# Gated vision-language block on eight cores: four skip additions moved behind the convolution, row statistics shared by three engines, one tile of values projected early, bf16 totals in the search

### What does this kernel compute?

```python
# x, ctx: (8, 256, 512); each core returns one batch element's rows
x = x + tanh(g_xattn[0]) * long_conv(layernorm(x), k, bias, ctx, ctx)   # causal convolution of v*x2, plus skip, times x1
x = x + tanh(g_ffn[0]) * experts(layernorm(x))      # softmax over 16 experts of all 2048 tokens,
                                                    # top 128 tokens of each expert, gated sum
x = x + tanh(g_xattn[1]) * attention(layernorm(x), ctx)   # 16 heads; keys, queries, values, weights rounded to integers
x = x + tanh(g_ffn[1]) * (layernorm(x) @ ternary(weight).T + bias)

# inside long_conv
kv = v[..., :, None, :] * x2[..., None, :, :]
y = irfft(rfft(kv) * rfft(k)) + kv * skip
out = einsum('bhijl,bhil->bhjl', y, x1)

# inside attention
kv = ctx @ Wkv + bkv                                # all 2048 context rows: keys and values
v = fake_quant(v, over all 2048 rows)
```

### Which lines change?

The additions of the last four skip terms (POOL) move from the end of the set-up block to the end of POOL's work in the convolution. PE projects the first tile of values after the last group of the convolution, inside the second block; values, keys and all that follows them come two beats earlier against MIX, ROUTE and the search. The statistics of the odd tiles in MIX are no longer made by DVE's bn_stats: the addition gives the row's sum, POOL makes the mean of it, ACT the sum of squares around the mean. The total of each search step is a matmul of bf16 operands instead of fp32 ones; counts are written as bf16. The splitting of the keys' bias (POOL) and one small copy (DVE) change places.

```diff
+BEHIND = 1
@@ set-up, vector
-            nc.vector.tensor_copy(m.bits_f[:, :, 0], m.bits[:, 0:STEPS, 0]).then_inc(consts_ready, 1)
@@ set-up, gpsimd
             for g in range(GROUPS):
-                for t in range(GROUP * g, GROUP * (g + 1)):
-                    skip_add(t)
+                if g + 1 < GROUPS:
+                    for t in range(GROUP * g, GROUP * (g + 1)):
+                        skip_add(t)
@@ convolution, gpsimd, after the last group
+            for n, t in enumerate(m.last_tiles):
+                nc.gpsimd.tensor_tensor(m.x[:, t, :], m.x[:, t, :], m.skip_stage[:, n, :], ALU.add)
@@ convolution, tensor, after the last group
+            pe.wait_ge(m.w_kv_loaded, 16)
+            pe.wait_ge(gated, NG - 1)
+            for t in range(BEHIND):
+                for n in range(NC):
+                    last = nc.tensor.matmul(m.psum[:, 2 + t, :], by_tile(m.cT)[:, n, t, :], m.w_kv[:, n, D:2 * D], start=(n == 0), stop=(n == NC - 1))
+                last.then_inc(m.values_done, 1)
@@ third block
-    VALUE_BEATS, BEATS = 2 * NT, 4 * NT
+    VALUE_BEATS, BEATS = 2 * (NT - BEHIND), 2 * (2 * NT - BEHIND)
@@ gpsimd
+        def mean(r):
+            pool.wait_ge(mix_added, r + 1)
+            nc.gpsimd.tensor_scalar(m.stats[:, r, 1:2], m.stats[:, r, 0:1], -1.0 / D, None, ALU.mult).then_inc(means_ready, 1)
+            nc.gpsimd.tensor_scalar(m.mean_var[:, r, 0:1], m.stats[:, r, 0:1], 1.0 / D, None, ALU.mult).then_inc(means_ready, 1)
@@
-        split_bias(m.k_bias_given, m.k_bias_rest, m.k_bias_parts, k_bias_loaded, k_bias_step)
         for b in range(END):
+            if b in MIX:
+                mean(PER * b + 1)
...
+            if b == ROUTE.start + 2:
+                split_bias(m.k_bias_given, m.k_bias_rest, m.k_bias_parts, k_bias_loaded, k_bias_step)
@@ tensor
-            nc.tensor.matmul(TOTAL, m.same_expert[:], m.count[:, 8:11], start=True, stop=True).then_inc(total_done, 1)
+            nc.tensor.matmul(TOTAL, m.same_expert16[:], m.reaching[:], start=True, stop=True).then_inc(total_done, 1)
@@
-                project(b // 2, b % 2)
+                project(b // 2 + BEHIND, b % 2)
@@ vector
             nc.vector.scalar_tensor_tensor(m.x[:, r, :], TURNED[r % TURNS], m.gates[:, 0:1], m.x[:, r, :],
-                                           ALU.mult, ALU.add).then_inc(mix_added, 1)
+                                           ALU.mult, ALU.add, accum_out=m.stats[:, r, 0:1] if r % 2 else None).then_inc(mix_added, 1)
@@
-                    if r:
+                    if r % 2:
                         moments(r - 1)
@@
-            for r in tiles:
+            for r in tiles[::2]:
                 nc.vector.bn_aggr(m.mean_var[:, r, :], m.stats[:, r, :]).then_inc(norm_stats, 1)
-            dve.wait_ge(norm_stats, tiles.stop + counted + len(tiles))
+            dve.wait_ge(squares_done, tiles.stop // 2)
+            nc.vector.tensor_scalar(m.mean_var[:, by_squares, 1], m.stats[:, by_squares, 2], 1.0 / D, None, ALU.mult).then_inc(norm_stats, 1)
@@ scalar
+        def squares(r):
+            act.wait_ge(means_ready, r + 1)
+            if r > 1:
+                act.wait_ge(squares_done, r // 2)
+            nc.scalar.activation(m.squares, m.x[:, r, :], ACT.Square, bias=m.stats[:, r, 1:2], accum_out=m.stats[:, r, 2:3]).then_inc(squares_done, 1)
@@
+                if b:
+                    squares(PER * b - 1)
+                if b == MIX.stop - 1:
+                    squares(NT - 1)
```

More of the change, by code:

```diff
@@ L88, in allocate @@
     m.same_expert = sb("same_expert", [P, P])
+    m.same_expert16 = sb("same_expert16", [P, P], BF16)
+    m.reaching = sb("reaching", [P, 3], BF16)
     m.tile_of = sb("tile_of", [P, NT // 2])
@@ L123, in allocate @@
     m.v_rounded = ctx.enter_context(nc.semaphore("v_rounded"))
+    m.values_done = ctx.enter_context(nc.semaphore("values_done"))
     m.experts_taken = ctx.enter_context(nc.semaphore("experts_taken"))
@@ L222, in allocate_later @@
     m.k_bias_parts = [keys[0:3, at:at + 256].bitcast(BF16) for at in (6656, 6912, 7168)]
+    m.squares = keys[:, 7424:7936]
     m.raw, m.quant = (keys[:, at:at + NC * D].rearrange("p (c n) -> p c n", c=NC) for at in (2048, 4096))
@@ L262, in load_and_transpose @@
     TILES = [*range(0, NT, NQ), *range(1, NT, NQ)]
+    m.last_tiles = TILES[-GROUP:]
     def tiles_of(g):
@@ L717, in mix_route_and_project @@
     keys_done = sem("keys_done")
-    values_done = sem("values_done")
+    values_done = m.values_done
     keys_scaled = sem("keys_scaled")
@@ L727, in mix_route_and_project @@
     keysT_done = sem("keysT_done")
+    means_ready = sem("mixed_means_ready")
+    squares_done = sem("mixed_squares_done")
     magnitudes_ready = sem("magnitudes_ready")
@@ L771, in mix_route_and_project @@
     WEIGH = COUNT + 4
-    REACH = range(3, VALUE_BEATS + 3, 2)
-    RANGE = REACH[-1]
+    RANGE = VALUE_BEATS + 1
     SCALED_HERE = [1, 3, 5]
@@ L800, in steps_at, with reached_at @@
         return [step] if rest == 0 and 0 <= step < STEPS else []
+    def reached_at(b):
+        return range(BEHIND + 1) if b == 3 else [(b - 3) // 2 + BEHIND] if b % 2 and 3 < b <= RANGE else ()
     def keys_of(t):
@@ L890, in split @@
             nc.gpsimd.tensor_tensor(parts[:, :, 2, :], k, parts[:, :, 1, :], ALU.subtract).then_inc(k_rest, 1)
-        split_bias(m.k_bias_given, m.k_bias_rest, m.k_bias_parts, k_bias_loaded, k_bias_step)
         for b in range(END):
+            if b in MIX:
+                mean(PER * b + 1)
             if b == MIX.stop - 2:
-                deviations(slice(0, EARLY), 2 * EARLY + 2)
+                deviations(slice(0, EARLY), EARLY + 3)
             if b == MIX.stop - 1:
-                deviations(slice(EARLY, NT), 2 * NT + 2)
+                deviations(slice(EARLY, NT), NT + 4)
+            if b == ROUTE.start + 2:
+                split_bias(m.k_bias_given, m.k_bias_rest, m.k_bias_parts, k_bias_loaded, k_bias_step)
             if b == SOFTMAX:
@@ L918, in project @@
             for c in (2 * half, 2 * half + 1):
-                for step in steps_at(2 * n + half, c % 2):
+                for step in steps_at(2 * (n - BEHIND) + half, c % 2):
                     total(step)
@@ L1103, in aggregate @@
         def aggregate(tiles, counted):
-            dve.wait_ge(norm_stats, tiles.stop + counted)
-            for r in tiles:
+            by_squares = slice(tiles.start + 1, tiles.stop, 2)
+            dve.wait_ge(norm_stats, tiles.stop // 2 + counted)
+            for r in tiles[::2]:
                 nc.vector.bn_aggr(m.mean_var[:, r, :], m.stats[:, r, :]).then_inc(norm_stats, 1)
-            dve.wait_ge(norm_stats, tiles.stop + counted + len(tiles))
+            dve.wait_ge(squares_done, tiles.stop // 2)
+            nc.vector.tensor_scalar(m.mean_var[:, by_squares, 1], m.stats[:, by_squares, 2], 1.0 / D, None, ALU.mult).then_inc(norm_stats, 1)
+            dve.wait_ge(norm_stats, tiles.stop // 2 + counted + len(tiles) // 2 + 1)
             nc.vector.tensor_scalar(m.var_eps[:, tiles.start:tiles.stop], m.mean_var[:, tiles.start:tiles.stop, 1],
@@ L1150, in count @@
                 nc.vector.tensor_scalar(reaching.rearrange("p a k -> p (a k)"), st, cands[:, step % 2, j:j + 1], None, ALU.is_ge, ALU.add,
-                                        accum_out=m.count[:, 8 + j:9 + j]).then_inc(count_ready, 1)
+                                        accum_out=m.reaching[:, j:j + 1]).then_inc(count_ready, 1)
         def decide(step):
@@ L1290, in vector @@
         nc.vector.memset(m.v_top[:], 0.0).then_inc(v_step, 1)
+        nc.vector.tensor_copy(m.bits_f[:, :, 0], m.bits[:, 0:STEPS, 0])
+        nc.vector.tensor_copy(m.same_expert16[:], m.same_expert[:])
         nc.vector.tensor_copy(m.cand[:, 0, :], m.bits[:, 0, :]).then_inc(cand_ready, 1)
@@ L1303, in vector @@
                 if b == MIX.stop - 1:
-                    moments(NT - 1)
-                    aggregate(range(EARLY, NT), EARLY + 1)
+                    aggregate(range(EARLY, NT), EARLY // 2 + 2)
             if b in ROUTE:
@@ L1325, in vector @@
                 step()
+            if b == 1:
+                for t in range(BEHIND):
+                    take_values(t)
             if b % 2 == 0 and 2 <= b <= VALUE_BEATS:
-                take_values(b // 2 - 1)
-            if b in REACH:
-                reach(REACH.index(b))
+                take_values(b // 2 - 1 + BEHIND)
+            for t in reached_at(b):
+                reach(t)
             if b == RANGE + 3:
@@ L1407, in scalar @@
                 nc.scalar.copy(m.expert_rows[r], EXPERTS[:, r, :]).then_inc(m.experts_taken, 1)
-            if b + 1 in REACH:
-                take_magnitudes(REACH.index(b + 1))
+            for t in reached_at(b + 1):
+                take_magnitudes(t)
             if b == RANGE + 6:
```

### Where does the old version spend its time?

The page is one execution under the profiler, slowest core; times in us unless marked ns, Lnnn a source line. Parts: engine busy times, 40 slices in busy tenths (PEclk is TensorE's granted clock), DMA queues, the critical chain, the costliest instruction groups (busy, mean ns, idle before and its releaser), DMA issues.

```text
span 619.9 us, 8640 instructions; the slowest of 8 cores (609.5 to 619.9 us)
## 1 busy us (share of the span) xinstructions
PE 556.2 (90%) x3297; PEld 380.0 (61%) x3297; DVE 533.0 (86%) x793; ACT 260.9 (42%) x292; POOL 259.8 (42%) x167
## 2 busy tenths in 40 slices
PE   1676899999999999997989999998999879888998
PEld 1453687887877888885657734444454445566665
DVE  2699599999998999999797379999798899899993
ACT  2755222232222322230423211114556658898981
POOL 1378986665675666740220100027577730300300
PEclk9898799999999999999899989998999979998999
DMA  6844069879897889881300700000000100000000
GB/s 195 261 136 108 1 85 139 122 99 122 105 108 105 86 111 90 99 84 24 85 1 2 187 1 1 1 0 2 0 1 1 69 0 2 2 3 1 2 19 18
DMA packets 24098, 38.37 MB, mean 62 GB/s; under 512 B 3605, under 2 KB 8469, under 8 KB 24058
## 3 DMA queue, kind: packets, MB, share of 16 engines
q1 hardware_dynamic: 24058, 37.83, 37.4%
HBM read 37.14 MB, written 0.69 MB: 61 GB/s over the span
## 4 chain that ended last, share of the span: by engine, by line
PE 29%; DVE 18%; issue 4%; ACT 1%; POOL 0%; DVEq 0%; ACTq 0%
PE psum L921 11%; DVE sb_work L1761 6%; PE psum L1610 2%; PE psum L1575 2%; PE psum L979 2%; PE psum L1564 2%; PE psum L948 2%; DVE sb_x L1095 1%; DVE sb_choice L1150 1%; PE psum L972 1%; DVE sb_stats L1101 1%; PE psum L1003 1%; PE psum L1593 1%; DVE sb_work L1241 1%; PE psum L1662 1%
## 5 line engine op out<-in xcount | busy, mean ns | idle before, releaser
L582 POOL TENSOR_TENSOR sb_region_c<-sb_region_a,sb_region_b 128x2048 f32<-128x2048 f32 x31 | 116.2, 3749 | 53.9 <-DVE sb_kv_low L639 53.3
L622 PE MATMUL psum<-sb_kv_high,sb_windows_high 128*128 128x512 f32 x320 | 126.2, 394 | 8.5 <-PEq L293 5.4
L921 PE MATMUL psum<-sb_region_d,sb_region_b 128*128 128x512 f32 x256 | 127.1, 622 | 3.3 <-DVE sb_work L1241 3.3
L571 ACT CAST sb_kv_high<-sb_region_c 128x2048 fp32r<-128x2048 f32 x31 | 59.1, 1908 | 161.5 <-PE psum L622 150.6
L622 PE MATMUL psum<-sb_kv_high,sb_windows_low 128*128 128x512 f32 x320 | 125.6, 392 | 0.0
L622 PE MATMUL psum<-sb_kv_low,sb_windows_high 128*128 128x512 f32 x320 | 125.5, 392 | 0.0
L1761 DVE TENSOR_SCALAR_CACHE_REDUCE sb_work<-psum,sb_small 128x1024 f32<-128x1024 f32 x64 | 79.7, 1276 | 1.9 <-PE psum L1564 1.5
L639 DVE TENSOR_TENSOR sb_kv_low<-sb_region_c,sb_kv_high 128x1792 fp32r<-128x1792 f32 x31 | 74.1, 2389 | 7.2 <-ACT sb_kv_high L571 7.2
L664 DVE TENSOR_TENSOR sb_region_c<-psum,sb_turned_ctx 128x2048 f32<-128x2048 f32 x31 | 71.0, 2292 | 6.7 <-PE psum L622 4.3
L622 PEld LDWEIGHTS psum<-sb_kv_high,sb_windows_high 128*128 128x128 f32 x320 | 60.7, 190 | 24.1 <-issue 11.5
L921 PEld LDWEIGHTS psum<-sb_region_d,sb_region_b 128*128 128x128 f32 x256 | 45.7, 197 | 42.2 <-issue 38.4
(11 more groups left out here) (248 smaller groups left out, 823.8 us busy)
## 6 DMA issues: line engine op xcount, KB each, us to landing
sb_windows_high<-k_parts SPq DMA_DIRECT2D x32, 256.0 KB, 6.2
sb_windows_low<-k_parts SPq DMA_DIRECT2D x32, 256.0 KB, 8.0
sb_x<-x SPq DMA_DIRECT2D x4, 1024.0 KB, 12.2
sb_region_c<-ctx SPq DMA_DIRECT2D x16, 256.0 KB, 7.8
sb_turned_ctx<-ctx_turned SPq DMA_DIRECT2D x32, 128.0 KB, 3.1
sb_region_d<-L_xattn_Wkv SPq DMA_DIRECT2D x4, 512.0 KB, 3.9
sb_keys<-L_ffn_weight SPq DMA_DIRECT2D x1, 1024.0 KB, 7.3
sb_x<-L_ffn_expert_w SPq DMA_DIRECT2D x1, 1024.0 KB
```

Of the source, the lines that this page charges most:

```text
L571: nc.scalar.copy(m.kv_high[:, u, :], m.kv[:, u, :]).then_inc(kv_high, 1)
L582: nc.gpsimd.tensor_tensor(four(m.kv[:, g % 2, :]), v[:, :, g, :].unsqueeze(2).to_broadcast(shape), c[:, :, g, :].unsqueeze(3).to_broadcast ...
L622: last = nc.tensor.matmul(m.psum[:, NC * u + lc, :], weights, rows[:, u, chunk], start=(mc == 0 and n == 0), stop=(mc == lc and n == len(p ...
L921: last = nc.tensor.matmul(out[:, u, :], cT[:, c, t, :], m.w_kv[:, c, column:column + D], start=(c == 0), stop=(c == NC - 1 and n < NT))
```

### How fast was the old version?

| | |
|---|---|
| time, median of 3 | 621.77 us |
| profiled execution | 621.85 us, span 619.9 us (cores 609.5 to 619.9) |
| granted TensorE clock | 0.964 to 0.981 by core |

### Faster or slower?

The kernel now needs 1.1% less time.

The changed kernel takes 614.7 us (median of 9 runs); its ratio to the kernel before is 0.9889, with a 95% interval of 0.9866 to 0.9911, that is 5.5 to 8.3 us less.

A forecast was written before the change was run, and what follows sets the result against it. Each place had its own bound: DVE at the set-up barrier and in MIX, PE in ROUTE and most of the keys. Savings of 2.3 - 0.5 + 2 + 3 + 0.5 + 3 = 10.3 us gave 611.5 us, between 606.5 and 616.5.

The forecast's parts named there:

- The saving of 3 us in the keys: Keys, PE mostly sets the pace: one tile less to project saves 3.4 to 3.8 us, 3 us after losses where DVE binds.
- the two in MIX, 5 us together: Seam before MIX, about 2 us from keeping PE's clock up, and MIX itself, 3 us from less DVE work.
- the search: Search totals: DVE's filler is as long as PE's answer, so cheaper totals save 0.5 us, only where expert products delay PE.
- 2.3 had been counted: End of set-up: without POOL's four additions the barrier waits for DVE, about 2.3 us less.
- the 0.5 allowed: Convolution's end: POOL is otherwise idle and DVE ends last, so the moved additions cost 0.5 us at most.
- The seam before MIX: PE idles 4.41 us, then runs at the lower clock; an early tile of values fills the gap, saving about 2 us.
- DVE's lighter load: MIX, paced by DVE: eight bn_stats go (5 us), the early tile's work comes in (1.4 us), PE's beat limits; 3 us saved.
- DVE's pile-up behind the search: Keys, where DVE binds (407 to 430 us): some of the 3.4 to 3.8 us saving is lost, leaving 3 us.

### Why was the prediction right, and where its steps missed?

The forecast was 611.5 us, in a range of 606.5 to 616.5, from five savings less one cost, 10.3 us in all. The kernel came out at 614.7, faster by 1.1%: direction and range held, but a third of the sum is missing. The saving of 3 us in the keys did not come at all, the two in MIX, 5 us together, came to 2.7, the search brought 1.2 more than was counted, and the range was wide enough to take that in.

The main cause of the measured gain is the move of POOL's four skip additions. With them put back at the end of the set-up the kernel takes 618.6 us instead of 614.7, so 3.9 of the 7.1 us hang on them (3.5 as the mean of all cores); made alone in the kernel before, they brought about 2 (619.8 against 621.6 us, with few runs; 2.8 as the mean of all cores). How much of this depends on the rest of the change is not settled. The set-up's barrier had waited for 7.4 us of additions of which DVE's last skip terms covered the first 5.2 (56.96 to 62.14 us), and the convolution now starts 2.2 us earlier as the mean of the cores; 2.3 had been counted. At the convolution's end the additions cost nearly nothing, since POOL was done there and DVE was not: on the fastest core that stretch took 224.0 us before and 224.1 after, against the 0.5 allowed. The additions were also slow because of what ran beside them: on the slowest core the one beside DVE's subtraction of two SBUF tensors took 3.31 us, where 1.26 is usual, the subtraction took 2.69 us and takes 2.27 without them, and a small copy on DVE took 1.13 us beside them and 0.16 without. The Trainium skill, in "SBUF — State Buffer", section "Who interferes with whom", says that a VectorE instruction with two SBUF inputs contends with a GpSimd instruction that reads SBUF. By that rule the trace agrees. In the new place the first addition meets such a subtraction too and takes 3.08 us instead of 1.28, but nobody waits for it; the reductions and the PSUM products beside the others kept their 2.3 us.

The seam before MIX, where PE stood idle and then ran at its lower clock, was counted at 2 us. The early tile of values takes 3.60 us in that gap of PE, and the transposes and projections after it take 1.09 and 1.88 us instead of 1.94 and 3.32; with the tile taken out of the changed kernel MIX and ROUTE are 1.9 us longer. The Trainium skill, in "TensorE: Matmul & The Clock Gate", section "What's actually happening", says that the clock of the array follows how busy it has been recently. The rows agree: after 4.41 us of idle time it ran at its lower level, after 1.07 us at the upper. The same effect at the start of the convolution, where matmuls went from 0.63 to 0.39 us, shortened nothing: that stretch is as long as before.

MIX itself was mis-sized: 3 us were counted for DVE's lighter load on top of the seam, and the two together measured 2.7, not 5. With all statistics on DVE again, MIX and ROUTE take 2.0 us more and the kernel 616.4 us, 1.7 more. The two terms are also not independent, as the sum had them. Against 62.2 us before the change, the shared statistics without the early tile gave 61.4, the early tile with all statistics on DVE 61.6, and both together 59.5: singly they bring 0.8 and 0.6 us, together 2.7. The new chain has a cost of its own as well. It sends means through POOL, whose program has a mean of a later tile ahead of the reciprocal root of the first ten; the root waits from 307.39 to 309.74 us, and DVE stands still for 1.24 us. What MIX would take without that wait, no run shows.

The search was mis-sized the other way: 0.5 us counted, 1.7 measured (38.3 to 36.6 us from the first to the last count; 616.6 us with fp32 totals put back, 1.9 more). I had read that DVE has filler work as long as PE's answer. That holds for every other step; in between PE's projection and expert product stood in the chain, so the shorter total was on it: two steps went from 5.28 to 5.02 us.

The step that failed is the keys: one tile less to project should have given 3 us, and the stretch from the last count to the last key split went from 96.3 to 96.6 us as the mean of the cores. I did count DVE's pile-up behind the search, as a small loss on a saving of 3.4 to 3.8 us. What I did not see is that the change moves every rounding of values two beats ahead against the search, so that 3.3 us of DVE's work land where DVE already binds. PE's wait there grows from 2.06 to 3.29 us. With the tile kept and only the roundings put two beats later, that wait is 1.37 us, the kernel takes 610.6 us, and the stretch takes 91.3 to 91.4 us on every core, from 94.1 to 98.6. With the early tile taken out and the roundings in these same beats the kernel takes 613.6 us and the stretch 94.6 to 96.3. So the tile's saving is real, 3.3 us between cores at the full clock (94.6 to 91.3); with the roundings early, 0.5 of it was left (94.6 to 94.1).

PE's clock comes on top. Behind a pause the next projection pass may run at the lower clock. Before the change all eight cores had one such pass (3.2 to 3.6 us for what takes 1.98); in the changed kernel five have two and three have none; with the roundings later none has any. Two of them lengthened the stretch by 3.3 to 4.5 us (97.4 to 98.6 against 94.1), one by 1.7 (96.3 against 94.6, without the early tile). Why the clock falls on some cores and not on others after the same wait, these runs do not show.

### What carries over to other kernels?

Before a barrier, look which engine ends last and whether what it does there is needed behind the barrier; if not, put it where that engine is idle and another one ends last. When a change takes beats out of a software pipeline, list everything that is placed by those beats, and check what it lands beside: a saving on PE came back only when DVE's work was moved away from the place where PE waited for DVE. Savings in one stretch are not terms of a sum when each is hidden behind the other; ask what each brings alone. When work is spread over more engines, look in each engine's program for what stands in front of the urgent instruction.

### What did the runs show of the hardware that was not expected?

- A pause of PE can cost twice: in the stretch behind the search, PE's wait for DVE can be followed by four projection passes at the lower clock, and by the same passes at the upper one with the same instructions in front. After a wait of 2.06 us they took 3.2 to 3.6 us on all eight cores before the change, and 2.5 to 2.6 on five cores and 1.98 on three in the kernel without the early tile; after a wait of 3.29 us, 2.5 to 3.8 on five cores and 1.98 on three; after 1.4 us, with the roundings later, 1.98 or 1.99 on all eight. The longer wait was not followed by a slow pass more often.
- The lower clock at the start of the convolution (0.77 of full speed between 60 and 75 us on all cores, 0.89 to 1.00 after the change) cost the convolution nothing: 225.8 against 225.7 us.
- POOL and DVE slowed each other in the set-up: one POOL addition of 128x512 took 3.31 us beside a DVE subtraction of two SBUF tensors and 1.26 alone, and a DVE copy of 128x15 took 1.13 us beside POOL's additions and 0.16 without them.
- A matmul total of 128x3 in fp32 is two instructions, with weight loads of 188 ns each; in bf16 it is one with 96 ns. The counts that DVE writes in bf16 cost the same to read out, 85 ns against 82.
